# Gathering v from DRAM straight into a block-diagonal buffer, and column groups innermost in the product with v

### What is the reference?

```python
qkv = jnp.einsum('sbe,fe->sbf', query, in_proj_weight)   # query: (16, 128, 128), x times its weights
qkv = qkv.reshape(seq_len, bsz, H, 3, head_dim)           # H = 16, head_dim = 8
q = qkv[..., 0, :]
k = qkv[..., 1, :]
v = qkv[..., 2, :]
scores = jnp.einsum('sbhd,tbhd->bhst', q, k) * scaling
probs = jax.nn.softmax(scores, axis=-1)
attn = jnp.einsum('bhst,tbhd->sbhd', probs, v)
attn = attn.reshape(seq_len, bsz, embed_dim)
out = jnp.einsum('sbe,fe->sbf', attn, out_weight)
```

### What was edited?

v is stored to DRAM with the blocks' rows as DRAM rows, and gathered with 32-byte runs straight into the diagonal blocks of `vbd`, which is set to zero once; the mask, the buffer `v_c` and GpSimd's multiply are gone. For that arrangement `qin` is written with the time step innermost, and the matmuls for q and k read it through a strided view. The gathers now wait for the product that read the buffer two chunks before, and the product waits for the gathers themselves. Its 32 matmuls walk the four column groups innermost.

```diff
         def v_blocks(queue, par, landed):
             for e in range(8):
-                queue.dma_start(v_c[16 * e:16 * e + 16, par, :, :],
-                                v_dram[par][:, 16 * e:16 * e + 16].rearrange("(o k) x -> k o x", o=CT)).then_inc(landed, 16)
+                rows = slice(16 * e, 16 * e + 16)
+                queue.dma_start(vbd[rows, par, :, e, :],
+                                v_dram[par][rows, :].rearrange("k (n x) -> k n x", x=8)).then_inc(landed, 16)
+
+        def v_rows(par):
+            return v_dram[par].rearrange("(e k) (o x) -> (k o) e x", e=8, o=CT)
+
+        def by_time(par):
+            return qin[:, par, :].rearrange("p (k o) -> p o k", o=CT)
...
-                sp.dma_start(v_dram[par], kv[:, par, 1, :]).then_inc(s_vd, 16)
+                sp.dma_start(v_rows(par), kv[:, par, 1, :].rearrange("p (e x) -> p e x", e=8)).then_inc(s_vd, 16)
                 sp.wait_ge(s_vd, 16 * c)
+                if c == 1:
+                    sp.wait_ge(vbd_zero, 1)
                 if c >= 2:
-                    sp.wait_ge(s_vbd, c - 1)
+                    sp.wait_ge(s_pv, c - 1)
                 v_blocks(sp, par, s_vc)
...
+            pool.memset(vbd[:, :, :, :, :], 0.0).then_inc(vbd_zero, 1)
...
-            def v_heads(c, par):
...
-                pool.tensor_tensor(vbd[:, par, :, :, :], bc(v_c[:, par, :, :].rearrange("p o (h e) -> p (o h) e", h=2), 2, 8),
-                                   bc(bc(vmask[:, :], 1, 2 * CT), 3, 8), ALU.mult).then_inc(s_vbd, 1)
...
-                    pe.matmul(bank[4][:, 128 * i:128 * i + 128], w_qkv[:, i, :], qin[:, par, :], start=True, stop=True)
+                    pe.matmul(bank[4][:, 128 * i:128 * i + 128], w_qkv[:, i, :], by_time(par), start=True, stop=True)
...
-                    pe.wait_ge(s_vbd, c)
+                    if b == 0:
+                        pe.wait_ge(s_vc0, 128)
+                    else:
+                        pe.wait_ge(s_vc, 128 * b)
...
-                    for g in range(4):
-                        for h in range(2):
-                            for o in range(2):
+                    for h in range(2):
+                        for o in range(2):
+                            for g in range(4):
                                 mm = pe.matmul(bank[6][32 * g:32 * g + 32, 64 * h:64 * h + 64],
                                                pt_par[:, o, h, 32 * g:32 * g + 32],
                                                vbd[:, odd, 2 * (2 * g + o) + h, :, :],
...
-                dve.tensor_tensor(qin[:, par, :], x_all[:, bass.ds(c * CH, CH)], wts[:, bass.ds(c * CH, CH)],
-                                  ALU.mult).then_inc(s_qin, 1)
+                at = slice(CH * c, CH * c + CH)
+                dve.tensor_tensor(by_time(par), x_all[:, at].rearrange("p (o k) -> p o k", o=CT),
+                                  wts[:, at].rearrange("p (o k) -> p o k", o=CT), ALU.mult).then_inc(s_qin, 1)
```

More of the change, by code:

```diff
@@ L69, in build @@
         kmask = sb("kmask", [128, 8])
-        vmask = sb("vmask", [128, 8])
         c2_w = sb("c2_w", [128, 3, 128])
@@ L108, in build @@
         kv = sb("kv", [128, 2, 2, CH])
-        v_c = sb("v_c", [128, 2, CT, 16])
         vbd = sb("vbd", [128, 2, CT * 2, 8, 8])
@@ L196, in build @@
         ld_x = [sem("ld_x" + str(g)) for g in range(len(GROUPS))]
-        zeros_set, q_setup, h0_set, s_div = (sem(n) for n in ("zeros_set", "q_setup", "h0_set", "s_div"))
+        zeros_set, vbd_zero, q_setup, h0_set, s_div = (sem(n) for n in ("zeros_set", "vbd_zero", "q_setup", "h0_set", "s_div"))
         (c_prod, c_sum, c_max, c_sub, c_exp, c_tot, c_rec, c_wts) = (
@@ L203, in build @@
             "u_1", "u_g", "u_2", "u_w", "n_sq", "n_fro", "n_neg", "n_sum", "n_rec", "n_x0"))
-        (s_qin, s_qkv, s_kv, s_qpar, s_kbd, s_v, s_vd0, s_vc0, s_vd, s_vc, s_vbd, s_sc, s_pmax, s_psub, s_exp, s_psum, s_prec,
+        (s_qin, s_qkv, s_kv, s_qpar, s_kbd, s_v, s_vd0, s_vc0, s_vd, s_vc, s_sc, s_pmax, s_psub, s_exp, s_psum, s_prec,
          s_pt, s_ptb, s_pv, s_att, s_attt, s_attc, s_o, s_res) = (sem(n) for n in (
-             "s_qin", "s_qkv", "s_kv", "s_qpar", "s_kbd", "s_v", "s_vd0", "s_vc0", "s_vd", "s_vc", "s_vbd", "s_sc", "s_pmax",
+             "s_qin", "s_qkv", "s_kv", "s_qpar", "s_kbd", "s_v", "s_vd0", "s_vc0", "s_vd", "s_vc", "s_sc", "s_pmax",
              "s_psub", "s_exp", "s_psum", "s_prec", "s_pt", "s_ptb", "s_pv", "s_att", "s_attt", "s_attc", "s_o",
@@ L246, in _ @@
             load_x(0)
-            for dst, src in ((w_qkv[:, :, :], "w_qkv"), (kmask[:, :], "kmask"), (w_o[:, :], "w_o"),
-                             (vmask[:, :], "vmask")):
+            for dst, src in ((w_qkv[:, :, :], "w_qkv"), (kmask[:, :], "kmask"), (w_o[:, :], "w_o")):
                 sp.dma_start(dst, d[src]).then_inc(ld_att, 16)
@@ L293, in _ @@
             sp.wait_ge(stored, 16 * (LAST + 2))
-        W_LOADS, U_LOADS, ATT_LOADS, FF_LOADS, V_LOADS, L1_LOADS = 16 * 1, 16 * 2, 16 * 5, 16 * 3, 16 * 2, 16 * 18
+        W_LOADS, U_LOADS, ATT_LOADS, FF_LOADS, V_LOADS, L1_LOADS = 16 * 1, 16 * 2, 16 * 4, 16 * 3, 16 * 2, 16 * 18
         @block.gpsimd
@@ L338, in k_heads @@
                 pool.wait_ge(s_kbd, c + 1)
-            def v_heads(c, par):
[L342 to L347, removed]
-                pool.tensor_tensor(vbd[:, par, :, :, :], bc(v_c[:, par, :, :].rearrange("p o (h e) -> p (o h) e", h=2), 2, 8),
-                                   bc(bc(vmask[:, :], 1, 2 * CT), 3, 8), ALU.mult).then_inc(s_vbd, 1)
-                pool.wait_ge(s_vbd, c + 1)
             def attention(c, par, front, back, ahead, ahead2):
@@ L354, in attention @@
                     k_heads(c + 1, 1 - par)
-                if front:
-                    v_heads(c, par)
                 if 4 <= c < 6:
@@ L940, in _ @@
             act.wait_ge(s_v, 1)
-            act.dma_start(v_dram[0], kv[:, 0, 1, :]).then_inc(s_vd0, 16)
+            act.dma_start(v_rows(0), kv[:, 0, 1, :].rearrange("p (e x) -> p e x", e=8)).then_inc(s_vd0, 16)
             q_parts(0, 0)
@@ L946, in _ @@
             act.wait_ge(s_vd0, 16)
+            act.wait_ge(vbd_zero, 1)
             v_blocks(act, 0, s_vc0)
```

### What did one profiled run look like?

How to read it: one execution, slowest core, us unless ns; L and a number is a source line. 1 busy time by engine, 2 the same in 40 slices (tenths; PEclk the granted TensorE clock), 3 DMA queues, 4 the chain that set the end, 5 groups by cost and what they waited for, 6 DMA issues and landing times.

```text
span 461.8 us, 13169 instructions
## 1 busy us (share of the span) xinstructions
PE 393.8 (85%) x4294; PEld 310.8 (67%) x4294; DVE 325.1 (70%) x1556; ACT 244.3 (53%) x1209; POOL 194.7 (42%) x498
## 2 busy tenths in 40 slices
PE   5778987989689997899899899899999999897762
PEld 4566766766344456688778788788788788686541
DVE  4476778595223548777787888888888888775674
ACT  2533433433335565546666666666666666553463
POOL 3236667577400433623633623624624624624000
PEclk9879999899999996555555555555555555555555
DMA  7411111011100000000000000000000000000000
GB/s 200 109 16 21 25 17 23 14 25 25 17 0 1 0 2 2 1 3 2 1 1 3 1 2 15 2 3 11 0 0 11 0 0 13 3 1 13 2 11 23
DMA packets 27142, 7.17 MB, mean 16 GB/s; under 512 B 21224, under 2 KB 26416, under 8 KB 27088
## 3 DMA queue, kind: packets, MB, share of 16 engines
q1 hardware_dynamic: 25216, 6.16, 5.9%
q10 hardware_dynamic: 1872, 0.34, 0.4%
HBM read 4.38 MB, written 2.10 MB: 14 GB/s over the span
## 4 chain that ended last, share of the span: by engine, by line
PE 49%; DVE 26%; issue 8%; ACT 8%; DMA 5%; SPq 3%; ACTq 1%; POOL 0%; DVEq 0%
PE psum L701 9%; PE psum L681 6%; PE psum L672 4%; PE psum L691 4%; PE psum L615 3%; SPq L229 3%; DMA v_dram<-kv 3%; DVE rh_hi L1465 3%; ACT g_r L1003 2%; DVE hg_hi L1511 2%; DVE rh_lo L1469 2%; DVE hg_lo L1515 2%; PE psum L682 2%; PE psum L709 2%; PE psum L719 2%
## 5 line engine op out<-in xcount | busy, mean ns | idle before, releaser
L395 POOL TENSOR_TENSOR fac_a<-root,inv_a 128x64 f32<-128x64 f32 x16 | 5.1, 319 | 137.7 <-DVE inv_a L1391 137.7
L1003 ACT ACTIVATE g_r<-psum 128x16 f32<-128x16 f32 x128 | 23.6, 185 | 57.1 <-PE psum L682 56.9
L678 PE MATMUL psum<-hg_hi,w_lo 128*128 128x16 f16 x254 | 47.5, 191 | 7.5 <-DVE hg_hi L1511 6.6
L335 POOL TENSOR_TENSOR kbd<-kv,kmask 128x1024 f32<-128x1024 f32 x16 | 32.7, 2043 | 43.1 <-ACT kv L902 14.8
L678 PEld LDWEIGHTS psum<-hg_hi,w_lo 128*128 128x128 f16 x254 | 33.0, 130 | 20.3 <-DVE hg_hi L1511 18.8
L1029 ACT ACTIVATE add<-psum 128x16 f32<-128x16 f32 x128 | 23.7, 185 | 43.0 <-PE psum L682 40.0
L681 PE MATMUL psum<-hg_lo,w_lo 128*128 128x16 f16 x254 | 38.4, 184 | 7.5 <-DVE hg_lo L1515 2.0
L679 PE MATMUL psum<-hg_hi,w_hi 128*128 128x16 f16 x254 | 43.2, 174 | 0.0
L1465 DVE TENSOR_TENSOR rh_hi<-g_r,hg 128x16 f16<-128x16 f32 x127 | 22.8, 179 | 29.0 <-ACT g_r L1003 27.0
L1012 ACT ACTIVATE h_rnn<-psum,b_rnn 128x16 f32<-128x16 f32 x128 | 35.6, 278 | 11.5 <-PE psum L682 11.3
L1511 DVE TENSOR_TENSOR_SCAN hg_hi<-keep,add 128x32 f16<-128x32 f32 x128 | 29.0, 227 | 15.3 <-ACT add L1029 11.0
(11 more groups left out here) (228 smaller groups left out, 1393.3 us busy)
## 6 DMA issues: line engine op xcount, KB each, us to landing
v_c<-v_dram SPq DMA_DIRECT2D x120, 8.0 KB, 1.8
v_dram<-kv SPq DMA_DIRECT2D x15, 64.0 KB, 1.6
out_t<-x_all SPq DMA_DIRECT2D x7, 128.0 KB, 1.9
x_all<-in_x SPq DMA_DIRECT2D x3, 256.0 KB, 5.0
w_ff<-in_w_ff SPq DMA_DIRECT2D x1, 512.0 KB, 7.8
w_rec<-in_w_rec SPq DMA_DIRECT2D x1, 256.0 KB, 5.7
w_qkv<-in_w_qkv SPq DMA_DIRECT2D x1, 192.0 KB, 2.6
x_all<-in_x SPq DMA_DIRECT2D x1, 192.0 KB, 3.8
```

The costliest lines, as they stand in the source:

```text
L678: pe.matmul(ps, w_lo[:, w, :], hi, start=False, stop=False, skip_group_check=True)
```

### What were the times without the change?

| | before |
|---|---|
| median of 3 runs | 464.39 us |
| profiled execution, its own time | 463.59 us |
| its span | 461.8 us |
| busy PE, DVE, ACT, POOL | 85%, 70%, 53%, 42% |
| mask multiply into vbd, L348 on POOL | 16 of 2011 ns |
| gathers `v_c<-v_dram`, SyncE's queue | 120 of 8 KB, landing after 1.8 us (median) |
| stores `v_dram<-kv`, SyncE's queue | 15 of 64 KB, landing after 1.6 us (median) |
| first chunk's store, ScalarE's queue | 64 KB, landing after 5.6 us |
| DMA queue q10 (hardware_dynamic) | 1872 packets, 0.34 MB, 0.4% of 16 DMA engines' span |

### What was predicted before the run?

The prediction took SyncE's queue to increasingly bound attention. Its terms, +3.5 (stores after idle time), +1.5 (first chunk), +0.2 (landing), -1.9 (mask) and -0.7 (product), summed to +2.6 us: 467 us, 8 in 10 between 457 and 481.

### What happened to the run time?

The kernel now needs 4.8% more time.

The changed kernel takes 484.63 us (median of 5 runs, 482.96 to 486.59) against 463.19 us for the kernel before, measured beside it: a ratio of 1.0484, 95% interval 1.0436 to 1.0531. It is slower by about 21 us. The profiled execution has a span of 482.8 us, against 461.8.

A forecast was written before the change was run, and what follows sets the result against it.

The forecast's parts named there:

- That SyncE's queue bounds the stage: Attention's 16 chunks, up to about 128 us: SyncE's queue increasingly sets the pace, waiting only 11.9 us for v.
- That the gathers' extra pieces stay hidden behind the issuing: Each chunk's eight gathers: 128 pieces per DMA engine need about 2 us, hidden behind 3.63 us of issuing.
- its slow case: Gathers in attention: small pieces hold up their issue too, by 1 us in each chunk, giving 481 us.
- The store's extra pieces: Stores of v, 1,024 pieces instead of 128: 0.75 us more each, 10.5 us over fourteen stores.
- The idle time of the queue as a cushion: SyncE's queue in attention: of 11.9 us idle, about 7 us absorbs the stores' added 10.5 us, leaving +3.5 us.
- The first chunk: Start of attention: the first store, issued by ScalarE among the input loads, gates ScalarE and adds 1.5 us.
- The end of the stage: Last chunk of attention: mask multiply removed, -1.9 us; last gathers land later, +0.2 us; shorter product, -0.7 us.
- mask -1.9: Last chunk: of 16 removed GpSimd mask multiplies only the last lies on the chain, saving 1.9 us.
- landing +0.2: End of attention: the last gathers land 0.2 us later.
- The product itself: Last chunk's product with v: 1.37 us, expected to fall by some 0.7 us once four column groups alternate.
- the expected gain: End of attention: -1.9 us from the last mask multiply and -0.7 us from the last product; earlier chunks gain too.

### Why was the prediction wrong?

The prediction was 467 us, with a range of 457 to 481 us; the time is 484.6 us. The main cause: the gathers of v were cut into 256 pieces of 32 B each instead of 128 of 64 B, which made SyncE's queue need 0.61 us instead of 0.43 us to issue one, 5.1 instead of 3.6 us for the eight of a chunk, and this queue sets the pace of the attention stage. With half of each gather left out (128 pieces of 32 B), and all else of the change in place, the kernel took 463.5 us, the time of the kernel before (ratio 1.000, 0.9968 to 1.0031).

Point by point:

- **That SyncE's queue bounds the stage** was right. In the changed kernel stores follow each other every (136.23 - 21.83) / 14 = 8.2 us (7.0 before), and from its first store on the queue either issues or waits for its own store to land, but for some 0.1 us between steps and 0.7 us of waiting for the product. Giving TensorE back its faster matmuls for q and k (412 to 275 ns) left the time at 485.4 us.
- **That the gathers' extra pieces stay hidden behind the issuing** is the step that failed. The prediction took the 3.63 us for issuing eight gathers as fixed and counted pieces only against the DMA engines' time. These engines were indeed not the limit (21 to 22% busy), but the issue itself grew: 61.4 us of issuing in the stage became 84.1, +22.7 us where the sum had 0. The prediction named this as its slow case, with 1 us a chunk; it measured 1.5. The Trainium skill, Perfetto Trace Analysis, What "DMA-bound" means, says of the window that the profile shows on the issuing sequencer's track that it "is descriptor generation, not data movement". By that rule this term would follow the pieces and not the bytes, and the gathers' issues agree: one takes 430 ns in the median with 128 pieces of 32 B and also with 128 pieces of 64 B, and 608 ns with 256 of 32 B. The stores' issues do not follow their own pieces (see what stays open, below).
- **The store's extra pieces** came out at the predicted size, in part by luck: predicted 0.75 us a store, measured 2.33 - 1.58 = 0.75 us from store to first gather in most chunks. But with the store alone put back that time fell only to about 1.8 us, so that some 0.55 us are the store's own pieces, and 0.2 us stay as long as the gathers have 256. In sum the wait grew by 6.6 us, not 10.5, since it had been long in four of the old chunks anyway (2.8 to 3.8 us). With the store alone put back the kernel took 477.6 us, 7 us less.
- **The idle time of the queue as a cushion** was right in kind: 7 us were expected to vanish, and 10.4 did, since the longer work filled nearly all of it.
- **The first chunk**: +1.5 us predicted, for ScalarE's store alone; +2.2 measured, and the gathers are the larger part of it, again by their issue (0.63 instead of 0.45 us each on ScalarE's queue). SyncE's first store came at 21.83 us, with the store alone put back at 20.99, with half of each gather at 20.05, and in the kernel before at 19.66.
- **The end of the stage**: up to the start of the last product -1.7 us were predicted (mask -1.9, landing +0.2), and -1.7 measured. The product itself was to fall by 0.7 us and fell by 0.3: it took 1.08 us, not the 0.65 it takes at full clock.
- **TensorE's clock** was missing. From the last product on, TensorE was granted 0.67 of its full clock on average, instead of 1.00, and its 45 matmuls there took 8.0 us instead of 6.2: +1.8 us. With half of each gather left out the clock was 1.00 again, and the stretch took 5.5 us. In all three profiled kernels with 256-piece gathers (the changed one, the one with the store put back, the one with `qin` in plain order) the last product took 1.08 us, and 0.65 us in all four others with its new order. So the low clock goes with the slower gathers; what in them lowers it is not shown, since TensorE's wait right before the product was 1.93 us in one of the three and 1.89 us in one of the four.

Summed over the spans: +2.2 + 22.7 + 6.6 - 10.4 - 1.7 + 1.8 - 0.2 = +21.0 us, which is 482.8 - 461.8 us.

Where the expected gain went: there was little to be had. With the queue's work put back to that of before (half of each gather left out, plain store), the kernel without the mask and with the new order took 460.0 us (ratio 0.993, 0.9897 to 0.9963). With two gathers in place of eight its four executions took 452.1 to 460.7 us, and its compute engines still needed 6.8 us a chunk, against 7.0 us before the change. In the kernel before, TensorE waited for GpSimd's multiply only ahead of the last two products, 3.6 us in all; elsewhere the multiply ran beside other work. The new order of the product alone, on the kernel before, cut that product from 1.37 to 0.65 us at full clock and left the time where it was (463.5 us, ratio 1.0009, 0.9957 to 1.0062).

What stays open: why an issue takes longer. For the gathers their own pieces count: the shortest issue was 302 ns with 128 pieces and 538 ns with 256. But the number of pieces is not the whole rule, since a store of 1,024 pieces of 64 B was issued in 0.39 us where the queue had been idle, against 0.33 us for 128 pieces of 512 B. Behind gathers a store's issue went with the gathers ahead of it and not with its own pieces: a store of 128 pieces took 0.54 us behind gathers of 256 pieces, and a store of 1,024 pieces took 0.38 us behind gathers of 128. And how far the lower clock took back what the shorter product gave was not isolated.

### What carries over to other kernels?

Before compute is moved into a finer DMA pattern, look at the timeline of the queue that issues it. If its issues stand back to back, do not take an issue's duration as fixed. Here a gather's followed the number of its contiguous pieces and not its bytes, while a store's did not follow its own pieces, so price each from a measured issue of the same shape. Sixteen multiplies of 2 us on an engine with idle time held the chain that ended last for only 2 us, and 0.18 us more on each of 120 issues cost 22 us. A queue first takes a new cost into its idle time; once that is gone, each round passes the cost on in full.

### What was not expected of the hardware?

- The issue of a gather to 16 partitions took 430 ns with 128 pieces, whether of 32 or of 64 B, and 608 ns with 256 pieces of 32 B.
- A matmul of 128x128 fp32 took 412 ns instead of 275 where its moving operand was read with a step of 32 B between elements, and 275 again with the plain view. In the changed kernel this was hidden: the plain view left the time at 485.4 us.
- VectorE's multiply that writes `qin` took 270 to 1795 ns before (median 489), the long ones beside GpSimd's multiply: that from 88.42 to 89.90 us ended just after the mask multiply of 87.80 to 89.75 did. After the change it took 371 to 395 ns in all chunks, and 275 to 291 ns where `qin` was written in plain order and the mask was gone: the long ones went with the mask multiply, and the strided write costs 0.1 us. The Trainium skill, SBUF — State Buffer, Who interferes with whom, says that a VectorE `tensor_tensor` with both inputs in SBUF contends with GpSimd's reads for a shared port; these durations agree.
- Four column groups in turn cut the 32 matmuls of 128x32 weights from 1.37 to 0.65 us at full clock.
